# A two-stage start regrouped: a scan's side products dealt out over its steps, and the next stage's first inputs loaded during the last scan

### Which function is being tuned?

```python
h = layernorm(x) * (1 + ca) + sa
xx = silu(causal_conv(h @ Wx.T)); z = h @ Wz.T          # 256 channels = 8 heads x 32
b, c = (xx @ Wb.T), (xx @ Wc.T)                         # 8 heads x 64 states each
dt = softplus(xx @ Wdt.T + b_dt); a = -exp(log_a)
# per head: state = exp(dt*a)*state + dt*b*xx ; y = c . state
y = ssd_scan(xx, b, c, dt, a) + d_param * xx
yn = normalise(y, over time and the head's 32 channels) * gn_w + gn_b
x = x + ga * ((yn * silu(z)) @ Wout.T)
h = layernorm(x) * (1 + cb) + sb
for i in range(6):                                      # the local layers
    q, k, v = split(shift_tokens(h) @ Wqkv[i])          # q, k: l2norm, scales, rotary tables
    h = local_attention(q, k, v) @ Wo[i] + h            # windows of 32
    h = ffn(shift_tokens(h)) + h
```

### What does the change do?

The change regroups the mixer's pieces and moves loads; no product, activation or vector operation is added or dropped. The B and C products of the next batch (`project_bc`, 0 to 5), which stood in steps 11 to 15, three of them in step 15, stand in steps 4 to 15, one to a step; product 7 moves from step 7 to step 3. The group norm of the batch before (`scanned`, `head_sums`, `head_norms`, `gated`, the output product, `residual`) starts one step earlier, and the second half of the scan's `outputs` follows its step by 3 and not by 4. The step-size chain (`project_dt`, `dt_in`, `dt_log`, `dt_sums`, `columns`) starts one to two steps later, and its last product stands behind the step's `spread` in TensorE's order. The decay factors are made 4 steps ahead and not 5. In the last scan the scores alternate between two pairs of PSUM banks from step 54 of 64 on, and not only from step 61 on.

The inputs of the first local layer get buffers that exist during the mixer: `wmod`, which is free once the modulation is computed, and `bc0`, which was half of `bcT` and is free when the third batch's scores are done. SyncE loads them while the mixer runs.

```diff
-        AHEAD, LAG = 5, 4
+        AHEAD, LAG = 4, (4, 3)
...
-        ALONE = SCAN - 4
+        ALONE = SCAN - STEPS_A + 5
...
+            sp.wait_ge(mod_mm, 1)
+            sp.dma_start(first.amask, t["amask"]).then_inc(first.tables, 16)
+            sp.dma_start(first.qkg, t["qkg"][0]).then_inc(first.qkg_in, 16)
+            sp.wait_ge(h_ready, norm(0, 1) + 1)
+            for tile in range(NT):
+                first.load_x(sp, X, 0, tile)
+            sp.wait_ge(g_mm, STEPS_A * (B - 1))
+            sp.dma_start(first.rotc, t["rotc"]).then_inc(first.tables, 16)
+            sp.dma_start(first.rots, t["rots"]).then_inc(first.tables, 16)
+            for g in range(NG):
+                sp.dma_start(first.wqkv[:, g], t["wqkv"][0, :, g]).then_inc(first.w_in[g], 16)
             sp.wait_ge(weights, 16 * len(REST))
...
             def pieces(s, g):
...
                 f, e, d = s + 1, s + 2, s - 1
+                if g == 0 and 0 < s < B:
...
+                    inputs_T(s, 1, Z[0])
...
-                if g == 4 and f < B:
+                if g == 3 and s < B:
                     pe.wait_ge(bc_ready, BC * s + 7)
-                    project_dt(f, Z[2])
-                if g == 5 and f < B:
-                    pe.wait_ge(zs_ready, FM * (f + 1))
-                    inputs_T(f, 0, Z[0])
-                    inputs_T(f, 1, Z[1])
-                if g == 5 and d >= 0:
+                    project_bc(s, 7, Z[2])
+                if g == 4 and d >= 0:
                     pe.wait_ge(gn_steps, GN_OPS * d + 12)
                     pe.matmul(PS[:, BY, 0:2 * FM], grpm[:], gst[:].rearrange("p a b -> p (a b)"),
                               start=True, stop=True).then_inc(gs_mm, 1)
-                if g == 6 and f < B:
-                    columns(f, Z[2])
-                if g == 7 and s < B:
...
-                    project_bc(s, 7, Z[2])
-                if g == 7 and d >= 0:
+                if g == 4 and f < B:
+                    pe.wait_ge(zs_ready, FM * f + 1)
+                    pe.wait_ge(xc_ready, FM * (f + 1))
+                    project_bc(f, 0, Z[0])
+                if g == 5 and f < B:
+                    pe.wait_ge(bc_ready, BC * s + 8)
+                    project_dt(f, Z[2])
+                if g == 6 and d >= 0:
                     pe.wait_ge(gn_steps, GN_OPS * (d + 1))
...
+                if g == 7 and f < B:
+                    pe.wait_ge(zs_ready, FM * (f + 1))
+                    project_bc(f, 1, Z[1])
...
+                if g == 8 and f < B:
+                    columns(f, Z[2])
...
-                    project_bc(f, 3, Z[0])
-                    project_bc(f, 4, Z[1])
-                    pe.wait_ge(bc_ready, BC * f + 3)
-                    project_bc(f, 5, Z[2])
+                    pe.wait_ge(bc_ready, BC * f + 6)
+                    inputs_T(f, 0, Z[2])
 
             def step(k):
+                for u in range(2):
+                    n = k - LAG[u]
+                    if 0 <= n < SCAN and n // NT % PAIRS == 2 * u + 1:
+                        outputs(n)
+                if 0 <= k < SCAN:
+                    scores(k)
                 if (k + AHEAD) % NT == 0 and k + AHEAD < SCAN:
                     spread((k + AHEAD) // NT)
-                if 0 <= k - LAG < SCAN and (k - LAG) // NT % 2:
-                    outputs(k - LAG)
-                if 0 <= k < SCAN:
-                    scores(k)
...
+class FirstInputs:
+
+    def __init__(self, ctx, nc, wmod, bc0):
+        flat = wmod[:].rearrange("p a n -> p (a n)")
+        self.xst = flat[:, 0:L].rearrange("p (i n) -> p i n", i=NT)
+        self.amask = flat[:, L:L + 4 * WIN * 2].rearrange("p (a n) -> p a n", a=2)
+        self.qkg = flat[:, L + 8 * WIN:L + 8 * WIN + 4 * QD].rearrange("p (a k d) -> p a k d", a=2, k=2)
+        n = 3 * GW * NG
+        self.wqkv = bc0[:, 0:n].rearrange("p (g n) -> p g n", g=NG)
...
-            load_qkg(0)
-            for g in range(NG):
-                load_qkv(0, g)
-            for tile in range(NT):
-                load_x(0, tile)
             for g in range(NG):
                 load_wo(0, g)
```

More of the change, by code:

```diff
@@ L77, in silu_table, with mixer @@
                                                        name=nc.get_next_instruction_name()))
-def mixer(nc, t, XR, X, XA, mod, PS, onesm, ident, epsc):
+def mixer(nc, t, XR, X, XA, mod, PS, onesm, ident, epsc, wmod, bc0, first):
     with ExitStack() as ctx:
@@ L108, in mixer @@
         cT = sb("cT", [P, 2, B])
-        wmod = sb("wmod", [P, 2, 6 * D])
         wxz = sb("wxz", [P, 2, INNER])
@@ L308, in scores @@
                 if k == ALONE + 1:
-                    pe.wait_ge(ln_vr, 3 * norm(B - 2, 1) + 1)
+                    pe.wait_ge(bc_ready, BC * B)
                 for q in range(2):
                     r = SN * q
-                    mm = pe.matmul(PS[:, scored(k) + q, 0:L - i * P], bcT[r:r + SN, b % 2, 0, m, i * P:(i + 1) * P],
-                                   bcT[r:r + SN, b % 2, 1, m, i * P:L], start=True, stop=True, tile_position=(r, 0))
+                    mm = pe.matmul(PS[:, scored(k) + q, 0:L - i * P], bcT[b % 2][r:r + SN, 0, m, i * P:(i + 1) * P],
+                                   bcT[b % 2][r:r + SN, 1, m, i * P:L], start=True, stop=True, tile_position=(r, 0))
                 mm.then_inc(g_mm, 1)
@@ L343, in pieces @@
                 f, e, d = s + 1, s + 2, s - 1
+                if g == 0 and 0 < s < B:
+                    if f < B:
+                        pe.wait_ge(xpad_ready, FM * f + 1)
+                    else:
+                        pe.wait_ge(bc_ready, BC * s + 5)
+                    inputs_T(s, 1, Z[0])
                 if g == 1 and s < B:
-                    pe.wait_ge(bc_ready, BC * s + 6)
+                    if s:
+                        pe.wait_ge(xdt_ready, 2 * s + 1)
+                    else:
+                        pe.wait_ge(bc_ready, 6)
                     project_bc(s, 6, Z[2])
                 if g == 2 and f < B:
-                    pe.wait_ge(bc_ready, BC * s + 6)
-                    if s == 0:
+                    if s:
+                        pe.wait_ge(xdt_ready, 2 * s + 2)
+                        pe.wait_ge(xpad_ready, FM * f + 2)
+                    else:
                         pe.wait_ge(cols_ready, 3)
+                        pe.wait_ge(bc_ready, 6)
                     project(f, 1, Z[0:2])
-                if g == 4 and f < B:
+                if g == 3 and s < B:
                     pe.wait_ge(bc_ready, BC * s + 7)
-                    project_dt(f, Z[2])
-                if g == 5 and f < B:
-                    pe.wait_ge(zs_ready, FM * (f + 1))
-                    inputs_T(f, 0, Z[0])
-                    inputs_T(f, 1, Z[1])
-                if g == 5 and d >= 0:
+                    project_bc(s, 7, Z[2])
+                if g == 4 and d >= 0:
                     pe.wait_ge(gn_steps, GN_OPS * d + 12)
@@ L375, in pieces @@
                     mm.then_inc(wout_mm, 1)
+                if g == 7 and f < B:
+                    pe.wait_ge(zs_ready, FM * (f + 1))
+                    project_bc(f, 1, Z[1])
                 if g == 8 and d >= 0:
                     if f < B:
-                        pe.wait_ge(xdt_ready, 2 * f + 1)
+                        pe.wait_ge(bc_ready, BC * f + 1)
+                    elif s < B:
+                        pe.wait_ge(xdt_ready, 2 * B)
                     mean(d, 1, Z[0])
+                if g == 8 and f < B:
+                    columns(f, Z[2])
                 if g == 9 and e < B:
[L381 to L385, removed]
+                    pe.wait_ge(bc_ready, BC * f + 2)
+                    mean(e, 0, Z[1])
+                if g == 9 and f < B:
+                    pe.wait_ge(cols_ready, 3 * (f + 1))
+                    project_bc(f, 2, Z[2])
                 if g == 10 and d >= 0:
-                    if f < B:
-                        pe.wait_ge(xdt_ready, 2 * f + 2)
-                    var(d, 1, Z[1])
+                    var(d, 1, Z[0])
+                if g == 11 and e < B:
+                    var(e, 0, Z[1])
                 if g == 11 and f < B:
[L391 to L395, removed]
+                    pe.wait_ge(bc_ready, BC * f + 3)
+                    project_bc(f, 3, Z[2])
                 if g == 12 and f < B:
@@ L494, in silus, with convolved @@
                     act.activation(zs[:, b, m, :], PS[:, banks[m], :], ACT.Silu).then_inc(zs_ready, 1)
+            def convolved(b):
                 if b >= B - 1:
@@ L514, in bc_out @@
                     act.wait_ge(g_mm, STEPS_A * (b - 1))
-                act.activation(bcT[:, b % 2, n % 2, n // 2, :], PS[:, bank, :], ACT.Copy).then_inc(bc_ready, 1)
+                act.activation(bcT[b % 2][:, n % 2, n // 2, :], PS[:, bank, :], ACT.Copy).then_inc(bc_ready, 1)
             def decay(pair, i):
@@ L544, in pieces @@
                 if g == 2 and f < B:
-                    silus(f, Z[0:2])
+                    silu_table(nc)
+                    convolved(f)
```

(94 more changed lines are left out.)

30 lines of the change are left out of this document (7 added, 23 removed).

### What does the profiler show before the change?

The page is one execution under the profiler, slowest core; times in us unless marked ns, Lnnn a source line. Parts: engine busy times, 40 slices in busy tenths (PEclk is TensorE's granted clock), DMA queues, the critical chain, the costliest instruction groups (busy, mean ns, idle before and its releaser), DMA issues. The chain is left out here.

```text
span 2579.7 us, 84906 instructions
## 1 busy us (share of the span) xinstructions
PE 2353.9 (91%) x33704; PEld 1342.0 (52%) x33704; DVE 1827.7 (71%) x4072; ACT 1583.4 (61%) x3942; POOL 1143.2 (44%) x1302
## 2 busy tenths in 40 slices
PE   6888669999999999999999999999999996899988
PEld 2333246666666666666666666666666652333323
DVE  4455568878788888778887887888787773465653
ACT  4555247777767777777677777767777762244433
POOL 1222156555555555555555555555555540022220
PEclk8888789999999999999999999999999996799988
DMA  1000032223222222223222232222222221000000
GB/s 61 0 1 1 0 95 58 52 57 73 54 58 54 66 70 51 55 51 83 55 56 54 59 75 50 58 54 70 63 57 54 48 45 36 1 1 1 5 4 9
DMA packets 200550, 115.89 MB, mean 45 GB/s; under 512 B 31840, under 2 KB 191456, under 8 KB 199904
## 3 DMA queue, kind: packets, MB, share of 16 engines
q1 hardware_dynamic: 200160, 110.45, 18.1%
HBM read 23.22 MB, written 1.05 MB: 9 GB/s over the span
## 5 line engine op out<-in xcount | busy, mean ns | idle before, releaser
L1484 POOL TENSOR_TENSOR qka<-qkc,qks 128x512 f32<-128x512 f32 x384 | 487.8, 1270 | 485.8 <-DVE qks L1537 483.6
L1491 POOL TENSOR_TENSOR qkr<-qka,rnc 128x512 f32<-128x512 f32 x384 | 412.7, 1075 | 57.0 <-POOL rnc L1488 0.3
L1182 PE MATMUL PS<-wqkv,xst 128*128 128x512 f32 x768 | 395.3, 596 | 19.1 <-DMA xst<-X 17.3
L1394 ACT ACTIVATE oT<-PS 128x256 f32<-128x256 f32 x384 | 148.1, 386 | 366.0 <-PE PS L1277 366.0
L1530 DVE TENSOR_TENSOR qkc<-PS,rc 128x512 f32<-128x512 f32 x384 | 263.0, 685 | 121.3 <-ACT qksq L1361 117.3
L1203 PEld LDWEIGHTS PS<-vv,pT 64*32 64x32 f32 x9216 | 128.8, 106 | 306.7 <-issue 303.7
L1537 DVE TENSOR_TENSOR qks<-PS,rs 128x256 f32<-128x256 f32 x768 | 285.6, 413 | 0.0
L1543 DVE TENSOR_REDUCE ssr<-qksq 128x8 f32<-128x512 f32 x384 | 258.7, 674 | 0.0
L1216 PE MATMUL PS<-ident,qkr 128*128 128x128 f32 x1536 | 251.8, 286 | 1.1 <-DVE qks L1537 1.1
L1367 ACT ACTIVATE qkT<-PS 128x512 f32<-128x512 f32 x384 | 228.1, 594 | 19.1 <-PE PS L1216 18.5
L1361 ACT ACTIVATE qksq<-PS 128x512 f32<-128x512 f32 x384 | 223.2, 581 | 13.4 <-PE PS L1182 13.1
(11 more groups left out here) (251 smaller groups left out, 4552.1 us busy)
## 6 DMA issues: line engine op xcount, KB each, us to landing
vv<-vrow SPq DMA_DIRECT2D x768, 65.0 KB, 2.1
vv<-vrow SPq DMA_DIRECT2D x576, 32.5 KB, 1.9
wqkv<-in_wqkv SPq DMA_DIRECT2D x24, 384.0 KB, 3.6
xst<-X SPq DMA_DIRECT2D x192, 32.0 KB, 1.9
fx<-XA SPq DMA_DIRECT2D x48, 128.0 KB, 2.7
vv<-vrow SPq DMA_DIRECT2D x192, 16.2 KB, 1.8
wog<-in_wo SPq DMA_DIRECT2D x24, 128.0 KB, 2.5
w<-in_w SPq DMA_DIRECT2D x6, 341.0 KB, 3.0
```

Source lines behind the costliest of these rows:

```text
L1182: pe.matmul(PS[:, BQK[u % 2], :], xst[:, tile, :], wqkv[:, g, 0:2 * GW], start=True, stop=True).then_inc(qk_mm, 1)
L1484: pool.tensor_tensor(qka[:, slot], qkc[:, slot], qks[:, slot], ALU.add).then_inc(add_done, 1)
L1491: pool.tensor_tensor(qkr[:, slot].rearrange("p a h d -> p (a h) d"), qka[:, slot].rearrange("p a h d -> p (a h) d"), rnc[:, slot].unsqueez ...
```

### How long did it take before?

| | before |
|---|---|
| time, median of 3 runs | 2578.57 us (2576.46 to 2579.35) |
| the profiled execution: time | 2581.6 us |
| the profiled execution: span | 2579.7 us |
| TensorE busy | 2353.9 us (91%) |
| VectorE busy | 1827.7 us (71%) |
| ScalarE busy | 1583.4 us (61%) |
| GpSimd busy | 1143.2 us (44%) |
| granted TensorE clock, whole span | 0.954 of full speed |

### Faster or slower?

Faster: a run takes 0.99% less time than it did.

| | before | after |
|---|---|---|
| time, median of 4 runs each | 2577.66 us (2576.46 to 2579.35) | 2552.3 us (2549.53 to 2555.07) |
| the profiled execution: time | 2581.6 us | 2549.53 us |
| the profiled execution: span | 2579.7 us | 2547.7 us |
| TensorE busy | 2353.9 us | 2341.4 us |
| granted TensorE clock, whole span | 0.954 | 0.961 |

The ratio is 0.9901, with a 95% interval of 0.9884 to 0.9918: the kernel became 25.4 us faster. The two profiled executions lie 32.0 us apart in span, since that of before was 3.9 us over its median and that of after 2.8 us under its own. So the traces show well where the time went, but their sum is some 6.7 us too large.

A forecast was written before the change was run, and what follows sets the result against it. The mixer was taken to have no single bound, with TensorE fullest but in-order and waiting. 2578.6 - 11 (handover) - 15 (mixer) = 2552.6 us, 8 times in 10 between 2536 and 2567.

The forecast's parts named there:

- 11 us at the handover: From last mixer result to local layers: the load wait goes, GpSimd's clears take its place, pipeline starts about 11 us earlier.
- 15 us in the mixer: Mixer: 9 us from step-size waits, 4 from weighted-score waits, 6 from the clock, less 4 for new waits: about 15 us.
- only GpSimd's own first addition would have to wait for them: Handover: GpSimd clears until 331.5 us at the least before its first addition, which started at 342.7.
- all moved loads into the last scan: SyncE: the moved loads fall into the last scan, where DMA is idle, so nothing there stands in the way.
- the low clock: Mixer: granted clock sinks around TensorE's waits; 6 us gained over three stretches, a third of 3 x 6.3 us.
- 9 of the 11.6 us: Mixer: 9 us gained of TensorE's 11.6 us of waits, in three places, for the cumulated step sizes.
- the stages behind the handover keep their length: Local layers behind the first 343 us: they run the same instructions and should keep their length.
- The 4 us set aside for new waits: Mixer: 4 us lost to new waits, as decay factors and second outputs have a shorter lead.
- The second pair of score banks: Last scan of the mixer: the last 11 steps can use two score buffers; no size of its own.
- The slower way that the forecast named: Scan: every step waits for decay or bank, 0.5 us over 64 steps, 32 us, about 2595 us; slower by over 0.2%: 0.03.

### Why the total was right, and some of its steps were not

The forecast was 2552.6 us and the time is 2552.3. It was the sum of 11 us at the handover and 15 us in the mixer; both terms were off, by about 4 us each and in opposite directions. That they cancel so closely is luck.

**The handover: 11 us forecast, 6.4 measured.** With the early loads alone the kernel took 2571.5 us against 2577.9. The forecast saw rightly that the loads would stop being the limit and that GpSimd's clears would take their place. The step that failed was that only GpSimd's own first addition would have to wait for them. TensorE waits for the same signal ahead of its whole loop, so the first projection starts at 304.12 us, when the last clear ends, and projection, squares and rotations then follow one after the other before GpSimd gets its input: its first addition comes 10.3 us behind the last mixer result, not 6. With TensorE's wait moved behind the first projection it came 6.0 us behind it, 10.9 us better than the 16.8 of before, which is the 11 us that I had counted. Even there the pipeline as a whole gained less: ScalarE's first copy of the turned queries and keys came 8.8 us earlier behind the last result than before (12.6 against 21.4). That kernel took 2544.7 us; 2.1 us of the further 7.6 are seen in the stretch that the edit touches. The forecast also put all moved loads into the last scan. The tiles were loaded around 158 us, in the second scan, and the tables and weights from 227 us on, at the end of the third; neither held the mixer up.

**The mixer: 15 us forecast, about 19 measured in time** (25.4 less the 6.4 of the loads). The direction was right, and that the low clock was the place to look: in the second of the four scans, steps 4 to 7 of its 16 took 27.9 us at a granted clock of 0.70 and now take 16.8 at 0.90. The step that failed is its cause: that putting the columns of the step sizes behind the spread would win 9 of the 11.6 us that TensorE waited for them. With the columns moved one step later alone the kernel took 2578.3 us, the same as before; the wait for them was gone, and TensorE's wait ahead of the scores for VectorE's weighting had grown from 20.0 to 28.7 us. TensorE hands its products to ScalarE and VectorE and needs theirs in turn, and the wait removed at one operand came back at another.

A second step failed: the forecast let the stages behind the handover keep their length. Against the kernel with the early loads alone, whose handover is the same, the changed kernel's last mixer result came 26.6 us earlier in the traces, but its span was only 20.8 us shorter. Of the difference, 2.4 us lie in the local layers and 3.3 in the last stage, both with the same instructions in both kernels. Each was traced once; whether this belongs to the change or to chance is open.

**The main cause.** Of the 25.4 us, 6.4 are the early loads. The rest is the mixer's, whose last result comes 27.8 us earlier in the traces: 7.3 us ahead of the first weighting (VectorE's first multiplication of scores and decay factors), from the place of the second spread, and 20.5 us behind it, from the regrouped pieces. In time the two are about 19 us together. From the first weighting to the last mixer result, a stretch that shows neither the loads nor the prologue, the kernel before took 263.3 us, the early loads alone 262.6, and the changed kernel 242.8. Dealing out the six products one to a step in the old order, in steps 8 to 13, took 262.7 us there (2577.4 us in all): nothing, because they moved into steps 8 to 11, where TensorE was already busy throughout (11.7 us became 16.8), while steps 4 to 7 kept their 27.4 us. The whole change with only three of the products put back into step 15 took 262.6 us there (2569.7 us in all, 17.4 more than with them dealt out): in the second scan steps 4 to 7 had their 16.8 us, but steps 8 to 11 took 19.6 us instead of 16.3, step 15 took 10.0 instead of 3.9, and steps 12 to 14 sank to a clock of 0.58. So the gain needs both: the new order, which takes waiting and work out of steps 4 to 7, and the dealing out, which keeps the later steps from filling up and emptying by turns.

This holds for the first and the second scan, where the three products put back cost 6.2 and 12.0 us. In the third they cost 1.0 us, and the new order had 5.8 of its 6.8 us without them (64.9 us before, 59.1 with the three put back, 58.1 in the changed kernel). And step 15 of that kernel, which holds the transposes as well, is fuller than it was before the change (10.0 us against 7.4), so part of the cost is that crowding.

**The order of spread and scores**, which the forecast named only beside the columns and gave no price, matters by itself. The first scores of the whole scan no longer stand behind the second spread, which waits for four decay tiles; so the first weighting came at 55.3 us and not at 62.6. With the spread back ahead of the scores the kernel took 2559.1 us, 6.8 us more than the changed kernel, with intervals that overlap. In its trace, from VectorE's first running sum of the step sizes to the last mixer result, it took 10.7 us more: 6.9 ahead of the first weighting, 7.1 in the first scan, and 3.3 less in the three scans behind it.

**The 4 us set aside for new waits** were too few for one of them: the output product, one step earlier, waits 15.5 us in four places for the group norm, 5.0 us in one place before. Two older waits shrank, that for the sums of the group norm from 5.9 to 3.2 us and that of the spread for decay factors from 7.5 to 6.3. The second pair of score banks, which serves the last ten steps (the forecast said 11), brought nothing that shows: the last scan took 68.5 us from its first weighting to the last result, 67.9 before.

The slower way that the forecast named, a lead of 4 steps making every step wait, did not come: TensorE's spreads waited for decay factors in two places only, 6.3 us in all, 4.9 of it ahead of the second spread at the very start.

What stays open: which part of the new order makes steps 4 to 7 short (the later step-size chain, with its columns in step 8 and so behind these steps, the transposes moved to steps 15 and 0, the earlier group norm or product 7 in step 3). The columns one step later alone, the places of products 3 to 5 and the place of the spread are ruled out as its only cause, as steps 4 to 7 of the second scan took 27.1, 16.8 and 16.8 us in those runs; the others were not tried apart.

TensorE's strict order of matmuls is what makes one late operand hold all later ones. The Trainium skill, "PSUM — Partial Sum Buffer", section "Engine vs sequencer instructions", says that matmuls start and complete in program order and that the queues of the other engines are strictly first in, first out; the trace agrees, as the wait that moved from the columns to the scores shows.

### What carries over to other kernels?

Cut a repeating stretch at one instruction of each step, and put length, busy time and granted clock of its blocks in a table: busy time times clock estimates the work, and its distance from the length tells which block has room. Do it for every scan and not for one: here the second scan lost 12.0 us where the third lost 1.0. Work moved from one full block to another gave nothing here, and a wait taken from TensorE at one operand came back at another; so try the parts of a regrouping apart before crediting any of them. Compare traces stage by stage too: stages with the same instructions differed by 3.4 us, more than some of the effects looked for. When a load leaves the critical path, look which signal the engine waits for next, and whether its first operations need it at all.

### What did the runs show of the hardware?

The granted clock decides how long the work behind a gap takes. In the timeline of the changed kernel, two products of the same size, 128x512 elements in two matmuls, took 1.13 us shortly behind the output product, at a granted clock of 1.00, and 2.07 us one wait later, at 0.50:

```profile
288.78 1.13 PE L255 MATMUL PS<-XR,onesm 128*128 128x512 f32 x2 [0.91 <-DVE XR L835]
...
291.35 2.07 PE L260 MATMUL PS<-lnsq,onesm 128*128 128x512 f32 x2 [1.44 <-ACT lnsq L488]
```

Ahead of the slow one stand 1.44 us of waiting, and more waits before that (0.91 us ahead of the fast one, 4.96 us ahead of the output product). The Trainium skill, "TensorE: Matmul & The Clock Gate", section "What's actually happening", names two levels, 1.2 GHz when idle and 2.4 GHz when busy; the factor of 1.8 between the two rows agrees with such a pair.

VectorE's casts seem to be held by a clear on GpSimd. In the timeline of the changed kernel, both casts that open the local layers took 1.90 us, and both end within 0.25 us behind GpSimd's clear of `vrow` (298.38 plus 1.82):

```profile
298.38 1.90 DVE L1619 CAST identb<-ident 128x128 bf16<-128x128 f32 x1 [0.33 <-PEq L82]
298.52 1.90 DVE L1620 CAST maskb<-wmod 128x256 bf16<-128x256 f32 x1
```

In the kernel before, the same casts took 1.01 us, and the first ended at 331.61 us, 0.08 us behind another clear. The Trainium skill, "SBUF — State Buffer", section "Who interferes with whom", says that VectorE and GpSimd share a pair of ports, that a cast can take it where its operands allow a mode with two ports, and that whoever issues first has it for the whole instruction; the traces fit that. No run here moved the clears away to prove it. It cost the first projection nothing, since the last clear ended 3.6 us behind the casts.

I had not expected the start to vary as much as it does: VectorE's first running sum of the step sizes stood at 39.4 to 39.8 us in six of the traces and at 37.3 and 37.5 us in the other two.
